# The products of K and V of one attention tile, in four bursts instead of two

### What is the reference?

```python
xn = _layernorm(x)
k = elu(heads(xn @ Wqk + bqk))           # q is the same
v = heads(silu(xn @ Wv + bv))
u = silu(xn @ Wu + bu)
kv = einsum('bhnd,bhne->bhde', k, v)     # 16 heads, each 32 x 32, summed over the 2048 tokens
out = u * layernorm(einsum('bhnd,bhde->bhne', q, kv)) * ln_g + ...
s = out @ Wo + bo
g = silu(ffn(xn))                        # silu(xn @ gate.T) * (xn @ up.T) @ down.T
return x + s * g
```

### Which lines change?

`accumulate_kv` now does one of the four quarters `m` (four heads over the four token blocks of the tile, 16 products, 32 matmul records). The quarters 0, 1 and 2 stand behind the fourth, fifth and sixth product of the group, the quarter 3 behind the seventh. Before, quarters 0 and 1 stood together behind the sixth product, and 2 and 3 together behind the seventh. The waits for the copied K and for V go with quarter 0, the signal to VectorE with quarter 3, as before.

```diff
-            def run_group(gamma, meanwhile=None, at_sixth=None):
+            def run_group(gamma, meanwhile=None, narrow=None):
...
                 one_product(gamma, 3, BC, S1, 3, True)
+                if narrow is not None:
+                    accumulate_kv(narrow, 0)
                 pe.wait_ge(p1_done, gamma + 1)
                 one_product(gamma, 4, BA, A12, 4, False)
+                if narrow is not None:
+                    accumulate_kv(narrow, 1)
                 pe.wait_ge(u3_done, gamma + 1)
                 one_product(gamma, 5, BD, A22, 5, False)
-                if at_sixth:
-                    at_sixth()
+                if narrow is not None:
+                    accumulate_kv(narrow, 2)
                 pe.wait_ge(c22_done, gamma + 1)
                 one_product(gamma, 6, BC, S4, 6, False)
...
-            def accumulate_kv(t, blocks):
-                if blocks.start == 0:
+            def accumulate_kv(t, m):
+                if m == 0:
                     pe.wait_ge(knat_done, NB * (t + 1))
                     pe.wait_ge(v_done, NB * (t + 1))
-                for m in blocks:
-                    for b in range(NB):
-                        for j in range(P // DH):
...
-                if blocks.stop == NK:
+                for b in range(NB):
+                    for j in range(P // DH):
+                        head = slice(m * P + j * DH, m * P + (j + 1) * DH)
+                        last = pe.matmul(bank[kv_bank(t)][j * DH:(j + 1) * DH, head], knat_home(t)[:, b, head],
+                                         v_home(t)[:, b, head], start=b == 0, stop=b == NB - 1)
+                if m == NK - 1:
                     last.then_inc(kv_ready, 1)
...
-                run_group(group(p, U0 + 1), at_sixth=lambda: accumulate_kv(2 * p, range(0, 2)))
-                accumulate_kv(2 * p, range(2, NK))
+                run_group(group(p, U0 + 1), narrow=2 * p)
+                accumulate_kv(2 * p, NK - 1)
                 transpose_k(2 * p + 1)
-                run_group(gate(p, 0), at_sixth=lambda: accumulate_kv(2 * p + 1, range(0, 2)))
-                accumulate_kv(2 * p + 1, range(2, NK))
+                run_group(gate(p, 0), narrow=2 * p + 1)
+                accumulate_kv(2 * p + 1, NK - 1)
```

More of the change, by code:

```diff
@@ L1766, in transpose_k @@
                     last.then_inc(knat_ready, 1)
-            def accumulate_kv(t, blocks):
-                if blocks.start == 0:
+            def accumulate_kv(t, m):
+                if m == 0:
                     pe.wait_ge(knat_done, NB * (t + 1))
                     pe.wait_ge(v_done, NB * (t + 1))
-                for m in blocks:
-                    for b in range(NB):
-                        for j in range(P // DH):
-                            head = slice(m * P + j * DH, m * P + (j + 1) * DH)
-                            last = pe.matmul(bank[kv_bank(t)][j * DH:(j + 1) * DH, head], knat_home(t)[:, b, head],
-                                             v_home(t)[:, b, head], start=b == 0, stop=b == NB - 1)
-                if blocks.stop == NK:
+                for b in range(NB):
[4 more added lines that the diff above has]
+                if m == NK - 1:
                     last.then_inc(kv_ready, 1)
```

### Where does the old version spend its time?

One profiled execution on the slowest core, in us unless ns is written; L12 is line 12 of the kernel. 1 busy time (PEld: TensorE's weight loads), 2 busy tenths in 40 slices (PEclk: granted clock), 3 DMA queues, 4 the chain that ended last, 5 costly groups with the idle time before them and its releaser, 6 DMA issues.

```text
span 688.2 us, 10357 instructions
## 1 busy us (share of the span) xinstructions
PE 680.9 (99%) x3616; PEld 563.5 (82%) x3616; DVE 492.8 (72%) x751; ACT 277.3 (40%) x477; POOL 333.9 (49%) x310
## 2 busy tenths in 40 slices
PE   8999999999999999999999999999999999999997
PEld 7778888888888888788888888888888888888886
DVE  6795365667688568778654376878797688969884
ACT  4578744344343434345455422224042313341340
POOL 4678679596878969782000013324140404134543
PEclk9999999999999999999999999999999999999999
DMA  6169997997848767461688975749585965724683
GB/s 236 55 216 345 325 308 260 312 394 262 304 142 287 241 247 269 174 224 35 213 299 290 305 233 161 250 135 365 160 311 170 379 215 171 261 76 150 248 311 148
DMA packets 99027, 163.25 MB, mean 237 GB/s; under 512 B 9888, under 2 KB 47008, under 8 KB 96160
## 3 DMA queue, kind: packets, MB, share of 16 engines
q1 hardware_dynamic: 98976, 162.58, 68.3%
HBM read 94.12 MB, written 68.43 MB: 236 GB/s over the span
## 4 chain that ended last, share of the span: by engine, by line
PE 92%; DVE 5%; issue 1%; ACT 1%; DMA 1%; SPq 0%; POOL 0%; DVEq 0%; ACTq 0%; POOLq 0%
PE bank L1637 29%; PE bank L1639 29%; PE bank L1638 29%; PE bank L1847 2%; PE bank L1764 1%; PE bank L1856 1%; PE bank L1776 1%; DVE hb L1410 1%; DMA raw<-in_w_v 1%; DVE hb L1351 1%; PE bank L1690 1%; DVE xt_lo L1276 1%; DVE xt_lo L1531 0%; DVE rb L1199 0%; PE bank L1654 0%
## 5 line engine op out<-in xcount | busy, mean ns | idle before, releaser
L1637 PE MATMUL bank<-xt_hi,wop_hi 128*128 128x512 f32 x352 | 137.8, 392 | 0.4 <-DVE xt_lo L1276 0.2
L1639 PE MATMUL bank<-xt_hi,wop_lo 128*128 128x512 f32 x352 | 137.1, 389 | 0.0
L1638 PE MATMUL bank<-xt_lo,wop_hi 128*128 128x512 f32 x352 | 137.0, 389 | 0.0
L1637 PE MATMUL bank<-xb_hi,wop_hi 128*128 128x512 f32 x272 | 107.1, 394 | 0.0
L1639 PE MATMUL bank<-xb_hi,wop_lo 128*128 128x512 f32 x272 | 106.0, 390 | 0.0
L1638 PE MATMUL bank<-xb_lo,wop_hi 128*128 128x512 f32 x272 | 105.9, 389 | 0.0
L741 POOL TENSOR_TENSOR hb<-hb 128x512 f32<-128x512 f32 x7 | 11.3, 1614 | 178.0 <-DVE hb L1433 178.0
L1063 ACT ACTIVATE h_hi<-hb 128x512 fp32r<-128x512 f32 x57 | 34.3, 631 | 126.2 <-DVE hb L1410 125.2
L1637 PEld LDWEIGHTS bank<-xt_hi,wop_hi 128*128 128x128 f32 x352 | 66.1, 188 | 15.1 <-DVE u L1334 1.1
L1637 PE MATMUL bank<-h_hi,wd 128*128 128x512 f32 x200 | 78.2, 391 | 0.1
L1639 PE MATMUL bank<-h_hi,wd 128*128 128x512 f32 x200 | 77.9, 389 | 0.0
(11 more groups left out here) (158 smaller groups left out, 1269.2 us busy)
## 6 DMA issues: line engine op xcount, KB each, us to landing
ops_dram<-wop_hi SPq DMA_DIRECT2D x60, 256.0 KB, 4.6
ops_dram<-wop_lo SPq DMA_DIRECT2D x60, 256.0 KB, 4.6
wop_hi<-ops_dram SPq DMA_DIRECT2D x60, 256.0 KB, 3.6
wop_lo<-ops_dram SPq DMA_DIRECT2D x60, 256.0 KB, 4.6
raw<-in_w_in SPq DMA_DIRECT2D x20, 512.0 KB, 4.2
wd<-seven_dram SPq DMA_DIRECT2D x7, 896.0 KB, 6.0
raw_down<-in_w_down SPq DMA_DIRECT2D x8, 512.0 KB, 5.4
q_dram<-rb SPq DMA_DIRECT2D x4, 1024.0 KB, 6.9
```

The lines of the kernel that those rows point to most:

```text
L1637: pe.matmul(out, w[0], a[0], start=first, stop=False, skip_group_check=onto)
L1638: pe.matmul(out, w[0], a[1], start=False, stop=False, skip_group_check=onto)
L1639: return pe.matmul(out, w[1], a[0], start=False, stop=last, skip_group_check=onto)
```

### How fast was the old version?

| | us |
|---|---|
| time, median of 3 runs | 690.42 |
| profiled execution, its own time | 689.98 |
| its span in the profile | 688.2 |
| TensorE matmuls, busy | 680.9 |
| VectorE, busy | 492.8 |
| GpSimd, busy | 333.9 |
| ScalarE, busy | 277.3 |
| granted TensorE clock (share of full) | 0.999 |

### What was predicted before the run?

TensorE was taken to bound the kernel. From 690.4 us, eight more passages add 2.6 and the saved hole takes off 0.3, giving 692.7 us, range 691.0 to 693.8.

### What happened to the run time?

The edit hardly moved the run time (+0.35%).

| | before | after |
|---|---|---|
| time, median, us | 690.40 (6 runs, 689.70 to 691.21) | 693.04 (6 runs, 692.59 to 694.56) |
| ratio to before, 95% interval | | 1.0035, 1.002 to 1.0049 |
| profiled execution, its own time | 689.98 | 693.88 |
| its span | 688.2 | 692.1 |
| granted TensorE clock | 0.999 | 0.999 |

The account below looks back on a forecast made before the run.

Parts of the forecast that it names:

- TensorE bounds the kernel: Whole kernel: matmuls cover 99% of the span, so time added between two TensorE instructions is added to the end.
- Each passage costs 0.32 us: TensorE, wide products to narrow and back: entry, drain and late second wide product; eight more passages add 2.6 us.
- The other side: Narrow bursts: cost is backlog growing with burst length, total stays, only the hole goes, 690.1 us; within 0.2% given 0.20.
- No new wait is expected: First burst of a tile: operands wanted about 2.7 us earlier, but K copies and V activations end before that.
- One idle hole of 0.28 us: Middle of one burst before the change, put down to issue; shorter bursts let instruction supply keep up, saving 0.3 us.
- The sum of 692.7 us: Whole kernel: 690.4 + 2.6 - 0.3 us; slower by over 0.2% given 0.74.

### Why was the prediction right?

The main cause of the measured slowdown (693.04 us after 690.40, ratio 1.0035, interval 1.002 to 1.0049) is a fixed price of about 0.32 us that TensorE pays each time it goes from full-width products to products in 32-column strips and back (a passage). The change cut the same strip products into twice as many runs of records without a break (bursts), and so made eight more passages. In the two tiles of 512 tokens where nothing else changed, the stretch of TensorE's program that holds them grew by 0.63 us for two more passages: 0.315 each, so 2.5 us for eight.

- TensorE bounds the kernel, so added time goes straight to the end: right. It is 99% busy before and after, and the four stretches that hold the narrow products grew by 2.44 us in sum, beside 2.4 us by the ratio.
- Each passage costs 0.32 us whatever the length of its burst, 2.6 us in all: right, mechanism and size. Between wide products a burst of 16, 32, 64 and 128 records delayed the second wide product behind it by 0.46, 0.58, 0.89 and 1.42 us. From 16 to 128 that is 8.6 ns a record, and 0.32 us is left at no records. With eight bursts of 16 per tile the kernel took 698.98 us, 8.1 over the kernel before for 24 more passages, 0.34 each.
- The other side, that the price is a backlog which grows with the burst, so that half a burst pays half and 690.1 us result: not borne out. By it a burst of 16 should cost a quarter of one of 64; it costs 52%.
- No new wait is expected: wrong. The operands that were thought of, K and V for the first burst, were indeed early: in the first tile ScalarE's copies of K ended at 70.35 us, and the burst began at 71.97. The wait came at the other end: the last burst now takes 0.39 us in place of 0.69, and the block addition that VectorE makes at that moment still takes 0.69, so VectorE takes the result 0.22 us later relative to the transposes, and the last four transposes, which reuse that bank, wait. It costs 0.20 us in each of the two tiles that are followed by transposes, 0.4 us in sum.
- One idle hole of 0.28 us in the middle of a burst of the kernel before is saved, since shorter bursts let the instruction supply keep up: right that it is absent, wrong in size, and its reason is not shown. It had cost 0.51 us, since the row names only the idle time that is left behind the 0.2 us of the record in front of it. Shorter bursts are not shown to be what removes it: with the first burst moved and both left at 64 records no hole was there either. With all 128 records in one burst there were holes of up to 1.3 us in or behind the bursts, and the kernel took 692.25 us beside 690.87.
- The sum of 692.7 us was good to 0.3 us. The passages carry it, but that it came so close is in part luck: the missed wait (+0.4) and the hole (0.2 dearer than taken) nearly cancel, and the hole was read from a single execution.

What makes a passage dear was tested only after the result. With the same heads computed as full 128x128 products, four bursts cost no more than two (698.19 us, ratio to the kernel before 1.0097, interval 1.0071 to 1.0123, against 699.16 us, 1.0109, 1.0082 to 1.0137), and a burst of 8 records cost half of one of 16 (0.89 and 1.79 us). So it is the change of the array's division, not any change to shorter products; full-width products of only 32 columns were not run. Before the first strip the weight loads stand idle for 0.35 us; at full width they go on without a gap. The Trainium skill has a rule for such a change in "TensorEngine Tiling (Array Packing)", section "Key Properties": changing the tiling mode, and not just the tile, drains TensorE. This case's trace agrees in the 0.35 us for which the loads stop; the 0.3 us there and back is this case's number, which the page does not give.

That the place of the bursts among the seven wide products of a group costs nothing that can be read was also shown: with the first burst put behind the fourth product but not split the kernel took 690.70 us beside 690.87 (ratio 0.9997, interval 0.9987 to 1.0006).

What stays open is where the holes come from. The profile puts them down to issue. A block of 16 KB of instructions was moved in front of each of the three holes that were traced, but also beside bursts with no hole, and not in front of one burst of 128 that ran slowly. The Trainium skill, in "Runtime: NRT & Kernel Launch", section "Instruction fetch mechanics", describes instructions as fetched in blocks while the engine runs, with the cost mostly hidden. No run here isolates the fetch, and holes that cost 0.5 to 1.3 us in or behind long runs of 9 ns records are not hidden, whatever makes them.

### What carries over to other kernels?

Products in column strips should stand together: each return between strips and the full array costs a fixed time (0.32 us here), which is read from one burst by taking the streaming of its records from the delay of the wide products around it. There may be an upper end too: bursts of 128 records ran into stalls of issue and were slower than bursts of 64 by a little (692.25 us beside 690.87, interval of the ratio 1.0002 to 1.0024), so here few bursts were best, but not the fewest. When a burst is shortened, look also at what the consumer on the other engine does at that moment, since its result may now be taken later than it is ready.

### What did the runs show of the hardware that was not expected?

- A full-width product of 128 columns between wide ones costs no passage that can be read: a burst of 8 records cost 0.89 us and one of 16 cost 1.79 us.
- Records in 32-column strips follow each other at 9 ns, against 0.11 us for full-width fp32 records of 128 columns (1.79 us for 16). One such strip product is two records, four of them 72 ns, and the full square that replaces them two records, 0.22 us.
- A stall of issue can show up late: in the kernel with one burst per tile the longest, 1.16 us idle, stood two wide matmuls behind the burst and not in it.
